# Routed experts of the first layer: routing weights through DRAM as broadcast tiles in place of a spreading product

## The chip, the cores and the metric

The kernel runs on one core of a Trainium2 chip. The metric is the device time of one execution in microseconds (us). The names of the engines follow the profile: PE is TensorE (PEld its weight loads), DVE is VectorE, ACT is ScalarE, POOL is GpSimd, SP is SyncE, which here only issues DMAs.

## The reference

Two transformer layers over 1024 tokens (2 sequences of 512) of width 256. Each layer adds attention and a mixture of experts, both computed from the same normalised input. What matters here is the mixture of the first layer:

```python
# _L0_ffn_ref; x2: 1024 x 256, LAT = 64, HID = 128, E = 16, K = 8, SCALE = 2.5
shared = x2 @ sw1.T * _sqrelu(x2 @ swg.T) @ sw2.T
xl = x2 @ Wdown.T
probas = jax.nn.sigmoid(x2 @ Wg.T)
_, idx = jax.lax.top_k(probas + biases, K)
p = jnp.take_along_axis(probas, idx, axis=-1)
p = p / p.sum(-1, keepdims=True) * SCALE
w_dense = jnp.zeros((T, E), x2.dtype).at[jnp.arange(T)[:, None], idx].add(p)
for e in range(E):
    ye = xl @ rw1[e].T * _sqrelu(xl @ rwg[e].T) @ rw2[e].T
    acc = acc + w_dense[:, e:e + 1] * ye
out = shared + acc @ Wup.T
```

Every expert is computed for every token, and the routing weight (zero for the eight experts not chosen) scales its result.

## The kernel before

The program is written engine by engine: each block (`@block.tensor`, `@block.vector`, ...) is one stream in a fixed order, and semaphores are the only tie between streams. There is no scheduler.

The first layer's attention is a software pipeline of units (a sequence and a head). After its last full round four "tail" slots (`attn_*_slot(..., GROUPS, 0..3, tail=True)`, each of steps 0 to 3) drain it, and the work of the mixture is woven between their steps: router logits, the latent `xl`, the shared expert (`mix0_shared`, `mix0_shared_prod`), the choice of experts (`mix0_choose`, `mix0_route` on DVE).

The routed experts follow. Activations stand transposed: 128 hidden units or 2 x 64 latent values on the partitions, 512 tokens of one sequence along the free axis. Step n = 2e + x treats expert e and sequence x. In a step:

- PE (`front`): the gate product into bank x (L667, L668: the high and low parts of the latent against the expert's split weights), the value product into bank 2 + x (the same two lines), and the spreading product into bank 4 + x (L671): a matrix `pick` with ones in two of its rows copies row e of the transposed weights `wT` to all 128 partitions.
- ACT (`mix0_scalar`): relu (L813) and square (L815) of the gate.
- DVE (`mix0_vector`): value times gate (L885), then that times the spread weights out of bank 4 + x (L889); every other step it copies the `pick` of the expert two ahead (L644).
- PE (`back_product`, L679) adds step n - 3 into the accumulators in banks 6 and 7.

POOL splits each expert's weights two experts ahead (`expert_split`, L636 and L640), and SP loads them (`expert_loads`, L614) into a ring of four buffers: expert e is loaded when the second back product of expert e - 4 is done. Steps 0 and 1 run ahead of the last tail slot, steps 2 to 31 after it. The stage ends with the shared expert's output product (L759), the last back products, and the up-projection (L780).

The weights get into `wT` so: DVE ends `mix0_route` with the weights `w` (tokens on partitions) and splits them (L860, L862); PE turns them in eight transposes (`mix0_turn_weights`, L730) in the third tail slot; ACT evicts them (`mix0_weights_out`, L802). Rows 32 to 127 of `wT` and `pick` are zeroed by POOL.

Of the kernel before, what the change touches and what calls it, by code (L numbers as in the profile page):

```python
# [43 lines left out]
def program(nc, a):  # L44
    with ExitStack() as ctx:
# [503 lines left out]
        def attn_loads(sp, g, first=False):  # L549
# [10 lines left out]
            if not first:  # L560
# [10 lines left out]
                    shared_out=(D,), lat_up=(D,), pick=(E0, P), route_bias=(E0,),  # L571
# [4 lines left out]
        M0 = layout(rarena, QK_R, expert=(RING, 2 * HID), pick=(RING, P), lat_hi=(TOKENS,), lat_lo=(TOKENS,))  # L576

        M0 |= layout(rarena, QK_R + V_R, skip=(QK_R,), w_split=(NT, 2 * E0), router_hi=(KC, E0), router_lo=(KC, E0),
                     down_hi=(KC, 2 * LAT), down_lo=(KC, 2 * LAT), gate_up_hi=(2, KC, HID), gate_up_lo=(2, KC, HID))

        M0 |= layout(rarena, RWORDS, skip=(QK_R + V_R + O_R,), wT=(TOKENS,))

# [8 lines left out]
        s_square, s_padded = sem("s_square"), sem("s_padded")  # L591
        s_ex_hi, s_ex_lo, s_pick = (sem(n) for n in ("s_ex_hi", "s_ex_lo", "s_pick"))
        s_front, s_relu, s_prod, s_weighted, s_hid, s_back = (sem(n) for n in (
            "s_front", "s_relu", "s_prod", "s_weighted", "s_hid", "s_back"))
        s_acc, s_out0, s_out0_added = (sem(n) for n in ("s_acc", "s_out0", "s_out0_added"))
        N_M0 = 8
# [4 lines left out]
        def mix0_loads(sp):  # L601
            for dst, name in ((B0["router"], "m0_router"), (B0["gate_up"], "m0_gate_up"),
                              (B0["shared_out"], "m0_shared_out"), (B0["down"][:, :, 0:LAT], "m0_down"),
                              (B0["down"][:, :, LAT:2 * LAT], "m0_down"), (B0["lat_up"], "m0_lat_up"),
                              (B0["pick"][0:2 * E0, :, :], "m0_pick")):
# [37 lines left out]
        def expert_pick(e, par):  # L643
            nc.vector.tensor_scalar(M0["pick"][0:2 * E0, par, :],  # L644
                                    B0["pick"][0:2 * E0, bass.ds(e, 1), :].rearrange("p o n -> p (o n)"),
                                    1.0, None, ALU.mult).then_inc(s_pick, 1)

# [11 lines left out]
        def front(pe, n, j, first=False):  # L659
# [65 lines left out]
        def mix0_turn_weights():  # L725
            nc.tensor.wait_ge(s_split0, 2)
            nc.tensor.wait_ge(s_relu, 1)
            nc.tensor.wait_ge(s_y_added, ATTN_DONE - 2)
            for t in range(NT):
                mm = nc.tensor.transpose(wT_bank[t // 4][0:2 * E0, (t % 4) * P:(t % 4 + 1) * P],  # L730
                                         f(M0["w_split"][:, t, :]), ident[:, :])
                if t % 4 == 3:
                    mm.then_inc(s_wT_ps, 1)

        def mix0_tensor(pe):
            def block_of(k, first=False, last=False):
                for j in range(BLOCK):
                    n = BLOCK * k + j
                    if j % 2 == 0:
                        pe.wait_ge(s_pick, RING * k + j // 2 + 1)  # L740
# [22 lines left out]
            pe.wait_ge(s_padded, 4)  # L763
# [35 lines left out]
        def mix0_weights_out():  # L799
            for x in range(2):  # L800
                nc.scalar.wait_ge(s_wT_ps, x + 1)
                nc.scalar.activation(M0["wT"][0:2 * E0, x * SEQ:(x + 1) * SEQ], wT_bank[x][0:2 * E0, :],  # L802
# [46 lines left out]
        def mix0_route(dve):  # L849
# [8 lines left out]
            route0(dve, nc.vector.tensor_tensor(w, chosen, total.rearrange("p (t o) -> p t o", o=1)  # L858
                                                .broadcast_to((P, NT, E0)), ALU.mult))
# [17 lines left out]
        def mix0_vector(dve):  # L877
            def block_of(k, first=False, last=False):
                for j in range(BLOCK):
# [3 lines left out]
                    if not (first and j < RING):  # L883
# [7 lines left out]
                    if not (last and j >= BLOCK - 4):  # L891
                        ahead = RING * k + j // 2 + 2
                        par = (j // 2 + 2) % RING
                        if j % 2:
                            if not (first and j < 4):
                                dve.wait_ge(s_front, 2 * ahead - 2 * (RING - 1))
                            else:
                                dve.wait_ge(s_ex_hi, ahead + 1)
                            expert_pick(ahead, par)
# [5 lines left out]
        def mix0_pool(pool):  # L905
# [3 lines left out]
            for k, part in enumerate((slice(2 * E0, LAT), slice(LAT, P))):  # L909
                nc.gpsimd.memset(f(M0["pick"][part, :, :]), 0.0).then_inc(s_padded, 1)  # L910
                pool.wait_ge(s_padded, k + 1)
            pool.wait_ge(s_score, QT * UNITS * GROUPS)
            for k, part in enumerate((slice(2 * E0, LAT), slice(LAT, P))):
                nc.gpsimd.memset(f(M0["wT"][part, :]), 0.0).then_inc(s_padded, 1)
                pool.wait_ge(s_padded, k + 3)
# [61 lines left out]
        def l1_pool_project(pool):  # L977
# [3 lines left out]
            pool.wait_ge(s_front, 2 * E0)  # L981
# [811 lines left out]
        def _(sp):  # L1793
# [23 lines left out]
        def _(pe):  # L1817
# [13 lines left out]
            for x in range(2):  # L1831
# [5 lines left out]
                if x == 1:  # L1837
# [31 lines left out]
        def _(act):  # L1869
# [13 lines left out]
            for x in range(2):  # L1883
# [3 lines left out]
                if x == 1:  # L1887
# [18 lines left out]
        def _(dve):  # L1906
# [21 lines left out]
            for e in range(2):  # L1928
                dve.wait_ge(s_ex_hi, e + 1)
                expert_pick(e, e)  # L1930
# [104 lines left out]
```

## Time and profile before

| | |
|---|---|
| median of 3 runs | 776.34 us (775.33 to 776.6) |
| the profiled execution's own time | 775.5 us |
| its span in the trace | 773.7 us |
| PE busy | 712.4 us, 92% |
| DVE busy | 476.3 us, 62% |
| ACT busy | 371.9 us, 48% |
| POOL busy | 319.6 us, 41% |
| moved by DMA | 28.09 MB, mean 36 GB/s |
| the stage of the routed experts | from 389.28 us (first gate product) to about 466 us |

Busy shares are means over stages with different limits. What counts for the change is the stretch from 376 to 466 us.

### The profile page before, as it was taken

Reading aid. Unit: us, or ns where it says so; the run is one execution under the profiler, and the core shown is the slowest. Engines: PE = TensorE matmul, PEld = TensorE weight load, DVE = VectorE, ACT = ScalarE, POOL = GpSimd, SP = SyncE. Lnnn points to the kernel's source line nnn. Section 1 sums busy time; section 2 is a strip of 40 time slices with the busy share of each in tenths; the row PEclk is TensorE's granted clock in tenths of the full one; section 3 lists DMA queues with packets and bytes.
Section 4 is the critical chain, followed back from the end, with each engine's and each line's share of the span. In section 5 each row is a group of like instructions: output and inputs, shape, how many; then the busy total and the mean of one; then the engine's idle time right before and its main releaser. Section 6 shows DMA issues by size and latency. Waiting matters only on the chain.

```text
span 773.7 us, 12908 instructions
## 1 busy us (share of the span) xinstructions
PE 712.4 (92%) x3844; PEld 547.6 (71%) x3844; DVE 476.3 (62%) x1181; ACT 371.9 (48%) x770; POOL 319.6 (41%) x403
## 2 busy tenths in 40 slices
PE   3989999999999999998989996889989887999996
PEld 2778888888888888888776665765333326677775
DVE  5567576675767576674657755985687736333333
ACT  2566465564646565562445641722666681222221
POOL 5556572467326562441423260812000002366664
PEclk9999999999999999998999997975899998999999
DMA  6101010011003000000021100252243000011111
GB/s 215 42 14 40 17 55 1 15 31 54 14 1 117 2 0 0 0 1 0 1 94 44 52 21 1 36 98 56 42 69 57 2 21 1 14 41 41 41 41 61
DMA packets 20132, 28.09 MB, mean 36 GB/s; under 512 B 5440, under 2 KB 12352, under 8 KB 20048
## 3 DMA queue, kind: packets, MB, share of 16 engines
q1 hardware_dynamic: 20080, 27.50, 13.5%
q8 instruction: 19, 0.31, 0.2%
q14 instruction: 33, 0.27, 0.1%
HBM read 20.08 MB, written 1.05 MB: 27 GB/s over the span
## 4 chain that ended last, share of the span: by engine, by line
PE 67%; DVE 13%; issue 11%; ACT 6%; DMA 1%; POOL 1%; SPq 0%; ACTq 0%; POOLq 0%; DVEq 0%
PE bank L332 12%; PE bank L1607 7%; PE bank L1655 4%; PE bank L679 4%; PE bank L1283 3%; PE bank L1303 3%; PE bank L294 3%; DVE farena L1381 3%; PE bank L263 3%; DVE bank L406 2%; ACT rarena L384 2%; PE bank L280 2%; PE bank L1271 2%; PE bank L282 2%; PE bank L281 2%
## 5 line engine op out<-in xcount | busy, mean ns | idle before, releaser
L499 POOL TENSOR_TENSOR farena<-farena,small 128x128 f32<-128x128 f32 (+3 forms) x128 | 91.4, 720 | 173.1 <-DVE small L427 170.7
L361 ACT ACTIVATE farena<-bank,small 128x128 f32<-128x128 f32 (+3 forms) x128 | 67.7, 529 | 109.4 <-DVE small L406 108.6
L1381 DVE TENSOR_REDUCE farena<-bank 128x1 f32<-128x512 f32 x128 | 80.3, 684 | 26.8 <-PE bank L1283 26.8
L332 PE MATMUL bank<-xnT_hi,rarena 128*128 128x512 f32 x256 | 83.9, 410 | 1.5 <-DVE xnT_lo L125 1.4
L1354 ACT ACTIVATE farena<-bank 128x1024 f32<-128x1024 f32 x64 | 62.6, 1021 | 35.6 <-PE bank L1271 35.4
L354 ACT ACTIVATE rarena<-bank 128x512 fp32r<-128x512 f32 (+3 forms) x128 | 55.7, 435 | 41.5 <-PE bank L294 41.2
L413 DVE TENSOR_TENSOR rarena<-bank,rarena 128x512 fp32r<-128x512 f32 (+3 forms) x128 | 62.1, 486 | 4.7 <-ACT rarena L354 4.2
L406 DVE CUSTOM_DVE_ANT_0 bank<-bank,mask 128x128 f32<-128x128 f32 (+3 forms) x128 | 62.9, 491 | 2.8 <-PE bank L310 1.9
L438 DVE SCALAR_TENSOR_TENSOR rarena<-bank,small,rarena 128x512 fp32r<-128x512 f32 x64 | 47.6, 744 | 22.6 <-ACT rarena L384 22.6
L294 PE MATMUL bank<-ident,farena 128*128 128x128 f32 x320 | 56.6, 275 | 0.0
L1763 DVE TENSOR_TENSOR farena<-bank,farena 128x512 f32<-128x512 f32 x22 | 15.2, 691 | 64.2 <-PE bank L1607 64.2
L308 PE MATMUL bank<-rarena 128*128 128x128 f32 (+3 forms) x128 | 50.2, 392 | 3.0 <-DVE rarena L438 3.0
L332 PEld LDWEIGHTS bank<-xnT_hi,rarena 128*128 128x128 f32 x256 | 46.8, 194 | 8.3 <-DVE xnT_lo L125 1.8
L1607 PE MATMUL bank<-xnT_hi,rarena 128*128 128x512 f32 x176 | 52.4, 399 | 0.0
L1283 PE MATMUL bank<-rarena 48*128 48x512 f32 x128 | 45.1, 504 | 7.9 <-DVE farena L1381 5.7
L263 PE MATMUL bank<-rarena 128*128 128x512 f32 (+3 forms) x128 | 43.8, 342 | 9.1 <-issue 5.9
L427 DVE RECIPROCAL small<-small 128x1 f32<-128x1 f32 x128 | 20.6, 161 | 47.2 <-ACT farena L361 47.2
L294 PEld LDWEIGHTS bank<-ident,farena 128*128 128x128 f32 x320 | 41.5, 143 | 9.1 <-issue 0.6
L384 ACT ACTIVATE rarena<-bank,small 128x512 fp32r<-128x512 f32 x64 | 43.9, 685 | 8.5 <-PE bank L332 8.4
L1473 POOL TENSOR_TENSOR farena<-farena 128x512 f32<-128x512 f32 x4 | 4.3, 1100 | 103.3 <-DVE farena L1464 103.3
L1553 POOL TENSOR_TENSOR rarena<-farena,scale 128x256 fp32r<-128x256 f32 x33 | 20.2, 611 | 55.7 <-PE bank L1655 28.5
L310 PE MATMUL bank<-rarena 128*128 128x128 f32 (+3 forms) x128 | 41.7, 326 | 0.0
(218 smaller groups left out, 1852.3 us busy)
## 6 DMA issues: line engine op xcount, KB each, us to landing
rarena<-rarena SPq DMA_DIRECT2D x96, 64.0 KB, 2.3
farena<-in_m_chunk SPq DMA_DIRECT2D x33, 128.0 KB, 2.0
farena<-in_w_qk SPq DMA_DIRECT2D x16, 256.0 KB, 2.6
farena<-in_m_expert SPq DMA_DIRECT2D x16, 192.0 KB, 2.4
farena<-in_w_v SPq DMA_DIRECT2D x4, 512.0 KB, 3.2
farena<-in_w_o SPq DMA_DIRECT2D x4, 512.0 KB, 3.2
X<-in_x SPq DMA_DIRECT2D x2, 512.0 KB, 4.4
out_x<-X SPq DMA_DIRECT2D x4, 256.0 KB, 2.5
```

The lines of the kernel that those rows point to most:

```text
L263: nc.tensor.matmul(out, v_hi[:, b, kt, hs], pT_hi[:, n, 0:w], start=(kt == 0), stop=False)
L294: mm = nc.tensor.transpose(pT_bank[i % 2][:, (q - i) * P:(q - i + 1) * P], prob[:, uu % 4, tri(q) + i * P:tri(q) + (i + 1) * P], ident[:, :])
L332: mm = nc.tensor.matmul(out, lhs, rhs, start=(m == 0), stop=(m == len(terms) - 1))
L361: nc.scalar.activation(prob[:, uu % 4, tri(i):tri(i) + w], score_bank[i % 2][:, 0:w], ACT.Exp, bias=neg_max[:, i:i + 1], scale=-1.0, accum ...
L384: nc.scalar.activation(out, proj_bank[n % 2][:, :], ACT.Identity, bias=bias).then_inc(s_proj_hi, 1)
L406: nc.vector.tensor_tensor_reduce(out=scores, in0=scores, in1=mask[:, SEQ - (i + 1) * P:SEQ], scale=-1.0, scalar=-ABSENT, op0=ALU.add, op1= ...
L413: nc.vector.tensor_tensor(pT_lo[:, i % 2, 0:w], pT_bank[i % 2][:, 0:w], f(pT_hi[:, i % 2, 0:w]), ALU.subtract).then_inc(s_pT_lo, 1)
L499: nc.gpsimd.tensor_tensor(p, p, row_inv[:, uu % 2, i:i + 1].broadcast_to((P, (i + 1) * P)), ALU.mult).then_inc(s_prob, 1)
L1283: nc.tensor.matmul(turn_bank("score", 2 * x + j)[:, :], pairs[rows, g % PAIR_RING, 0, i * P:(i + 1) * P], pairs[rows, g % PAIR_RING, 1, :] ...
L1354: nc.scalar.activation(L1p["pT"][:, t % PROB_RING, :, :], turned_bank[t % 2], ACT.Exp, scale=DH1 ** -0.5).then_inc(s_prob1, 1)
L1381: nc.vector.tensor_reduce(L1b["row_max"][:, q % 2, i, 2 * (n // QT % 2) + j:2 * (n // QT % 2) + j + 1], turn_bank("score", 2 * n + j), X_AXIS,
L1607: mm = nc.tensor.matmul(out, w[:, k, c * P:(c + 1) * P], v[:, c, half], start=(m == 0), stop=(m == 2 * KC + 1))
```

## The change

The weights are no longer spread by PE. They are turned unsplit, evicted by ACT into rows 0 to 15 of `N0["acc"]`, written to a DRAM tensor `routed0` (16 x 1024, 64 KB), and for each expert SP loads row e, 4 KB, broadcast to 128 partitions (512 KB) into a ring of four tiles `weights0`. DVE's second product reads that tile in place of bank 4 + x. `pick`, `wT`, `w_split`, their copies, memsets and waits are gone. The transposes and their evictions stand one tail slot earlier. POOL's `expert_split` waits for the value products of expert e - 4 where it waited for the spreading product.

```diff
+        def expert_weights(sp, e, par):
+            sp.dma_start(weights0[:, par, :], routed0[bass.ds(e, 1), :].broadcast_to((P, TOKENS))).then_inc(s_weights0[par], 16)
+
+        def mix0_weights_turn(sp):
+            sp.wait_ge(s_wT, 2)
+            sp.dma_start(routed0, N0["acc"][0:E0, :]).then_inc(s_routed0, 16)
+            sp.wait_ge(s_routed0, 16)
+            sp.wait_ge(s_score, QT * UNITS * GROUPS)
+            for e in range(RING):
+                expert_weights(sp, e, e)
...
             if not first:
-                pool.wait_ge(s_front, 2 * e - 2 * (RING - 1))
+                pool.wait_ge(s_value0, 2 * e - 2 * (RING - 1) + 2)
...
-            if not (first and j < 2):
-                pe.wait_ge(s_weighted, n - 1)
-            nc.tensor.matmul(bank[4 + x][:, :], M0["pick"][:, par, :], M0["wT"][:, half],
-                             start=True, stop=True).then_inc(s_front, 1)
...
-            nc.vector.tensor_copy(M0["w_split"][:, :, 0:E0], w).then_inc(s_split0, 1)
-            dve.wait_ge(s_split0, 1)
-            nc.vector.tensor_tensor(M0["w_split"][:, :, E0:2 * E0], w, f(M0["w_split"][:, :, 0:E0]),
-                                    ALU.subtract).then_inc(s_split0, 1)
...
-                    dve.wait_ge(s_front, n + 1)
                     dve.wait_ge(s_prod, n + 3)
-                    nc.vector.tensor_tensor(G0["prod"][:, j % RING, :], bank[4 + j % 2][:, :], G0["prod"][:, j % RING, :],
-                                            ALU.mult).then_inc(s_weighted, 1)
...
+                    if j % 2 == 0:
+                        dve.wait_ge(s_weights0[j // 2], 16 * k + 16)
+                    nc.vector.tensor_tensor(G0["prod"][:, j % RING, :], weights0[:, j // 2, (j % 2) * SEQ:(j % 2 + 1) * SEQ],
+                                            G0["prod"][:, j % RING, :], ALU.mult).then_inc(s_weighted, 1)
...
             for e in range(RING):
                 expert_loads(sp, e, e, first=True)
+            mix0_weights_turn(sp)
             l1_loads(sp)
             with sp.Fori(1, E0 // RING) as k:
                 for par in range(RING):
                     expert_loads(sp, RING * k + par, par)
+                    expert_weights(sp, RING * k + par, par)
...
-                if x == 1:
+                if x == 0:
                     mix0_turn_weights()
```

PE's stream at the third tail slot, before (L718 is the shared expert, L294 the attention's transposes, L263 to L265 its value products, L730 the transposes of the weights):

```order
L718 MATMUL bank<-xnT_hi,rarena 128x512 x2
L294 MATMUL bank<-ident,farena 128x128 x2
L263 MATMUL bank<-rarena 128x384
L264 MATMUL bank<-rarena 128x384
L265 MATMUL bank<-rarena 128x384
L730 MATMUL bank<-ident,rarena 32x128 x8
L294 MATMUL bank<-ident,farena 128x128
L263 MATMUL bank<-rarena 128x256
```

The changed kernel's PE stream at the second tail slot, where the transposes are L735 and the shared expert is L723:

```order
L723 MATMUL bank<-xnT_hi,rarena 128x512 x2
L294 MATMUL bank<-ident,farena 128x128 x2
L263 MATMUL bank<-rarena 128x384
L264 MATMUL bank<-rarena 128x384
L265 MATMUL bank<-rarena 128x384
L735 MATMUL bank<-ident,farena 16x128 x8
L294 MATMUL bank<-ident,farena 128x128
L263 MATMUL bank<-rarena 128x256
L264 MATMUL bank<-rarena 128x256
L265 MATMUL bank<-rarena 128x256
L294 MATMUL bank<-ident,farena 128x128 x4
L263 MATMUL bank<-rarena 128x128
```

The eight transposes stand 22 rows earlier, ahead of the last step of the second tail slot; behind them in that slot only the attention's work follows.

PE's stream in a step of the loop, before (gate, value, spreading, back product):

```order
L667 MATMUL bank<-rarena 128x512
L668 MATMUL bank<-rarena 128x512
L667 MATMUL bank<-rarena 128x512
L668 MATMUL bank<-rarena 128x512
L671 MATMUL bank<-rarena 128x512
L679 MATMUL bank<-farena 128x512
```

And in the changed kernel, where the front products are L676 and L677 and the back product is L684:

```order
L676 MATMUL bank<-rarena 128x512
L677 MATMUL bank<-rarena 128x512
L676 MATMUL bank<-rarena 128x512
L677 MATMUL bank<-rarena 128x512
L683 REGISTER_ALU
L684 MATMUL bank<-farena 128x512
```

The spreading product is gone and nothing takes its place on PE.

SP's stream in the changed kernel (a piece of the difference, L616 the first four experts' loads, L626 the weights' way out, L621 the broadcast loads, L952 the first load of the second layer):

```order
+L616 DMA farena<-in_m_expert 128x384 x4
+L626 DMA routed<-farena 16x1024
+L621 DMA rarena<-routed 128x1024 x4
+L952 DMA farena<-in_l_w 128x1536
```

One small write to DRAM and four broadcast loads now stand between the first four experts' loads and the second layer's; later each expert's load is followed by one broadcast load.

## Rows read from the trace of the kernel before

**Rows 1.** The head of the profile page.

```profile
span 773.7 us, 12908 instructions
```

**Rows 2.** Windows: busy time (x instructions) of each engine, granted clock, DMA share, GB/s.

```profile
389.00:466.00 77.00, 75.85 (x296) 51.92 (x297) 49.29 (x81) 40.70 (x67) 30.78 (x38) 1.00 0.17 53
```

**Rows 3.** Chain that ended last, one step of the loop: start us, us, what.

```profile
425.68 0.86 PE bank L679 x2
426.54 0.23 PE bank L667
...
427.47 0.23 PE bank L671
```

**Rows 4.** The same chain, first and last back product at the loop's pace.

```profile
401.44 0.86 PE bank L679 x2
...
457.98 1.72 PE bank L679 x4
```

**Rows 5.** Timeline of one step: start us, us, engine line, [idle before <-releaser].

```profile
429.06 0.60 ACT L813 ACTIVATE farena<-bank 128x512 f32<-128x512 f32 x1 [0.68 <-PE bank L668]
...
429.69 0.63 ACT L815 ACTIVATE farena<-farena 128x512 f32<-128x512 f32 x1
...
430.53 0.69 DVE L885 TENSOR_TENSOR farena<-bank,farena 128x512 f32<-128x512 f32 x1 [0.46 <-ACT farena L815]
...
431.33 0.69 DVE L889 TENSOR_TENSOR farena<-bank,farena 128x512 f32<-128x512 f32 x1
```

**Rows 6.** Timeline of the tail slots around the turned weights.

```profile
380.05 0.39 PE L263 MATMUL bank<-rarena 128*128 128x256 f32 x1 [1.13 <-DVE rarena L413]
...
386.13 1.03 PE L730 MATMUL bank<-ident,rarena 128*32 128x128 f32 x8
...
386.76 1.06 ACT L802 ACTIVATE rarena<-bank 32x512 fp32r<-32x512 f32 x2 [0.58 <-PE bank L730]
...
387.74 0.25 ACT L354 ACTIVATE rarena<-bank 128x128 fp32r<-128x128 f32 x1
...
388.23 0.68 DVE L874 TENSOR_TENSOR farena<-bank,farena 128x512 f32<-128x512 f32 x1
...
389.28 0.47 PE L667 MATMUL bank<-rarena 128*128 128x512 f32 x1 [0.36 <-DVE farena L874]
```

**Rows 7.** Timeline of DVE beside POOL in `mix0_route`.

```profile
376.36 0.74 POOL L640 TENSOR_TENSOR rarena<-farena,rarena 64x256 fp32r<-64x256 f32 x1
...
376.54 0.70 DVE L853 TENSOR_TENSOR farena<-farena 128x128 f32<-128x128 f32 x1
...
377.28 0.29 DVE L854 TENSOR_TENSOR farena<-farena 128x128 f32<-128x128 f32 x1
```

**Rows 8.** Groups of DVE by shape: busy us, mean ns | idle before.

```profile
L1010 DVE TENSOR_TENSOR rarena<-farena,rarena 128x512 fp32r<-128x512 f32 x4 | 2.7, 675 | 0.0
```

**Rows 9.** Timelines of SP and POOL: an expert's load and split.

```profile
404.49 20.52 SPq L614 DMA_DIRECT2D farena<-in_m_expert  x6
...
406.90 0.61 POOL L636 TENSOR_TENSOR rarena<-farena,scale 128x256 fp32r<-128x256 f32 x1 [13.72 <-issue]
407.59 0.73 POOL L640 TENSOR_TENSOR rarena<-farena,rarena 64x256 fp32r<-64x256 f32 x1
```

**Rows 10.** DMA issues: KB each, median us from issue to landing.

```profile
farena<-in_m_chunk SPq DMA_DIRECT2D x33, 128.0 KB, 2.0
...
farena<-in_m_expert SPq DMA_DIRECT2D x16, 192.0 KB, 2.4
farena<-in_w_v SPq DMA_DIRECT2D x4, 512.0 KB, 3.2
...
bo_row<-in_b_o SPq DMA_DIRECT2D x1, 128.0 KB, 4.2
...
scale<-in_scale SPq DMA_DIRECT2D x1, 1.0 KB, 4.0
```

**Rows 11.** Window of the second layer's loads; the two last columns are DMA share and GB/s.

```profile
392.00:394.00 2.00, 2.00 (x19) 2.00 (x18) 1.79 (x4) 0.44 (x1) 1.10 (x2) 1.00 0.96 374
```

More of the change, by code:

```diff
@@ L570, in program @@
         B0 = layout(farena, FWORDS, skip=(ATTN_F,), router=(KC, E0), down=(KC, 2 * LAT), gate_up=(2, KC, HID),
-                    shared_out=(D,), lat_up=(D,), pick=(E0, P), route_bias=(E0,),
+                    shared_out=(D,), lat_up=(D,), route_bias=(E0,),
                     expert=(RING, 2 * HID + 2 * LAT), e=(NT, E0), p=(NT, E0), b=(NT, E0), left=(NT, E0),
@@ L575, in program @@
         QK_R, V_R, O_R = 2 * GROUP * 2 * KC * P, 2 * KC * GROUP * P, 2 * GROUP * D
-        M0 = layout(rarena, QK_R, expert=(RING, 2 * HID), pick=(RING, P), lat_hi=(TOKENS,), lat_lo=(TOKENS,))
-        M0 |= layout(rarena, QK_R + V_R, skip=(QK_R,), w_split=(NT, 2 * E0), router_hi=(KC, E0), router_lo=(KC, E0),
+        M0 = layout(rarena, QK_R, expert=(RING, 2 * HID), lat_hi=(TOKENS,), lat_lo=(TOKENS,))
+        M0 |= layout(rarena, QK_R + V_R, skip=(QK_R,), router_hi=(KC, E0), router_lo=(KC, E0),
                      down_hi=(KC, 2 * LAT), down_lo=(KC, 2 * LAT), gate_up_hi=(2, KC, HID), gate_up_lo=(2, KC, HID))
-        M0 |= layout(rarena, RWORDS, skip=(QK_R + V_R + O_R,), wT=(TOKENS,))
+        weights0 = f(layout(rarena, RWORDS, skip=(QK_R + V_R + O_R,), weights=(RING, TOKENS))["weights"])
+        routed0 = nc.dram_tensor("routed0", [E0, TOKENS], F32).ap()
+        s_routed0 = sem("s_routed0")
+        s_weights0 = [sem(f"s_weights0_{k}") for k in range(RING)]
         N0 = layout(farena, ATTN_F, shared_hid=(TOKENS,), acc=(TOKENS,), shared_gate=(2, SEQ), shared_prod=(2, SEQ))
@@ L590, in program @@
         s_ex_raw = [sem(f"s_ex_raw{i}") for i in range(RING)]
[L591 to L594, printed above, removed]
+        s_square = sem("s_square")
+        s_ex_hi, s_ex_lo = sem("s_ex_hi"), sem("s_ex_lo")
+        s_relu, s_prod, s_weighted, s_hid, s_back = (sem(n) for n in (
+            "s_relu", "s_prod", "s_weighted", "s_hid", "s_back"))
         s_acc, s_out0, s_out0_added = (sem(n) for n in ("s_acc", "s_out0", "s_out0_added"))
-        N_M0 = 8
+        N_M0 = 7
         def mix0_loads(sp):
@@ L603, in mix0_loads @@
                               (B0["shared_out"], "m0_shared_out"), (B0["down"][:, :, 0:LAT], "m0_down"),
-                              (B0["down"][:, :, LAT:2 * LAT], "m0_down"), (B0["lat_up"], "m0_lat_up"),
-                              (B0["pick"][0:2 * E0, :, :], "m0_pick")):
+                              (B0["down"][:, :, LAT:2 * LAT], "m0_down"), (B0["lat_up"], "m0_lat_up")):
                 sp.dma_start(dst, a[name]).then_inc(s_m0_raw, 16)
@@ L641, in expert_split @@
             pool.wait_ge(s_ex_lo, e + 1)
[L643 to L646, printed above, removed]
         BLOCK = 2 * RING
@@ L725, in mix0_turn_weights @@
         def mix0_turn_weights():
-            nc.tensor.wait_ge(s_split0, 2)
+            nc.tensor.wait_ge(s_split0, 1)
             nc.tensor.wait_ge(s_relu, 1)
@@ L729, in mix0_turn_weights @@
             for t in range(NT):
-                mm = nc.tensor.transpose(wT_bank[t // 4][0:2 * E0, (t % 4) * P:(t % 4 + 1) * P],
-                                         f(M0["w_split"][:, t, :]), ident[:, :])
+                mm = nc.tensor.transpose(wT_bank[t // 4][0:E0, (t % 4) * P:(t % 4 + 1) * P],
+                                         B0["w"][:, t, :], ident[:, :])
                 if t % 4 == 3:
@@ L886, in block_of @@
                                             ALU.mult).then_inc(s_prod, 1)
-                    dve.wait_ge(s_front, n + 1)
                     dve.wait_ge(s_prod, n + 3)
-                    nc.vector.tensor_tensor(G0["prod"][:, j % RING, :], bank[4 + j % 2][:, :], G0["prod"][:, j % RING, :],
-                                            ALU.mult).then_inc(s_weighted, 1)
[L891 to L899, printed above, removed]
+                    if j % 2 == 0:
+                        dve.wait_ge(s_weights0[j // 2], 16 * k + 16)
+                    nc.vector.tensor_tensor(G0["prod"][:, j % RING, :], weights0[:, j // 2, (j % 2) * SEQ:(j % 2 + 1) * SEQ],
+                                            G0["prod"][:, j % RING, :], ALU.mult).then_inc(s_weighted, 1)
                     if first and j == 1:
@@ L908, in mix0_pool @@
                 expert_split(pool, e, e, first=True)
[L909 to L915, printed above, removed]
             for x in range(2):
@@ L980, in l1_pool_project @@
             nc.gpsimd.memset(f(R1["pairs"][:, :, 1, :]), 1.0).then_inc(s_ones, 1)
-            pool.wait_ge(s_front, 2 * E0)
+            pool.wait_ge(s_value0, 2 * E0 + 2)
             for w in range(3):
@@ L1886, in _ @@
                 attn_scalar_slot(act, GROUPS, 1 + x, tail=True, steps=(2,))
-                if x == 1:
+                if x == 0:
                     mix0_weights_out()
@@ L1927, in _ @@
             attn_vector_slot(dve, GROUPS, 2, tail=True, steps=(1,))
-            for e in range(2):
-                dve.wait_ge(s_ex_hi, e + 1)
-                expert_pick(e, e)
             attn_vector_slot(dve, GROUPS, 2, tail=True, steps=(2, 3))
```

9 lines of the change are left out of this document (3 added, 6 removed).

## The prediction

> **What bounds the kernel now.** I began with the page's head for the span, 773.7 us [rows 1], then read the windows over the routed experts. From 389 to 466 us PE is busy for 75.85 of 77 us at the full granted clock, the other engines for 49 us or less, and the DMA engines for a share of 0.17 [rows 2]. The chain of work says whether that busy PE sets the pace: through the loop it is made of PE's pieces alone. One step is a back product of 0.86 us and five pieces of 0.23 us, four for the front products and one for the spreading product, 2.02 us from one back product to the next [rows 3]. The first back product at that pace stands at 401.44 and the last at 457.98 [rows 4]: 56.54 us, 28 steps of 2.02. So a PE instruction taken out of the step is worth its slot, provided that nothing else fills the step.
>
> The timeline of a step says how near the others are. ACT takes 0.60 and 0.63 us, DVE 0.69 and 0.69 us with 0.11 us between the two [rows 5]. The gate product of that step has its slot at 428.56: the back product before it starts one step after 425.68, at 427.70, and lasts 0.86. Measured from there, relu starts at +0.50, value times gate ends at +2.66, the weighted product starts at +2.77 and ends at +3.46.
>
> **The spreading product goes.** (2.02 - 0.86)/5 = 0.232 us in each of 32 steps: 7.4 us, if PE still sets the pace at a step of 1.79 us. For that every loop through another engine must be shorter:
> - ACT: 0.60 + 0.63 and 0.03 between, 1.26 us a step.
> - DVE: value times gate 0.69, gap 0.11, and the weighted product, now from SBUF twice instead of once from PSUM. The trace has the same shape and kind at 0.675 us [rows 8]. 1.48 us a step. The copies of `pick` go as well.
> - Bank of the value: step n + 2 writes it at 2 x 1.79 + 0.46 = +4.04, value times gate is done at +2.66. Back product: the third step after has its slot at 3 x 1.79 + 0.93 = +6.30, the weighted product ends at +3.46.
>
> **DVE against POOL.** The new product reads SBUF twice, and POOL splits weights beside it. In `mix0_route` a DVE product of two SBUF tiles took 0.70 us while POOL ran L640 (376.36 to 377.10), and the next of the same shape, after it, 0.29 us [rows 7]: it waited, rather than ran slower, and ended 0.14 us after POOL. [...] What it costs here, from rows: POOL's two splits take 0.61 and 0.73 us [rows 9] for each expert, that is each two steps. If a weighted product has to wait for one of them, at most 0.73 us, the other split fits into the 0.80 us of the next value product and its gap. So a pair of steps costs DVE at most 2 x 1.48 + 0.73 = 3.69 us against PE's 3.58, and mostly less; the leads above (1.4 and 2.8 us) carry such delays. I take nothing in the loop. Once it counts: in steps 0 and 1, ahead of the last tail slot, POOL's splits run on from its shared product, the weighted product of step 0 falls beside one, and DVE's addition to X, which PE waits for there, comes right behind. I take 0.25 us of loss, between 0 and 0.73.
>
> **The transposes move.** In the third tail slot they stand in the path: PE spends eight slots on them, ACT evicts 0.58 us after they start, and L354, which carries the attention on, starts at 387.74, right behind the two evictions; DVE's L874 and the first gate product at 389.28 follow from it [rows 6]. Without them the single attention transpose stands at 386.13, and 0.27 us of it and 0.05 later, at 386.45, ACT could start L354: 1.29 us earlier. In the second tail slot PE is idle for 1.13 us before L263, waiting for DVE [rows 6], and DVE's two splits of `w` are gone from that place, so the transposes (0.87 us of slots) fit about there; but ACT's 1.06 us of evictions now delay the next L354, and I count 0.25 us for that. Net gain 1.04 us. The bounds are 1.29 (all hidden) and about 0 (the evictions cost there what they cost before).
>
> **The way through DRAM.** The evictions end near 380.5. The small write is like a load of its size or above, 2.0 to 2.4 us [rows 10], then four broadcasts are issued, the first landing 3.2 us later by the 512 KB load of the same 4 KB rows: about 386.5, with the first weighted product at about 391. The cover is 4.5 us. The four together (2.1 MB) at 374 GB/s [rows 11] take 5.6 us; expert 1's is wanted only after the tail slot, near 397. The second layer's loads queue behind them on SP and in the DMA engines; they are not wanted before the loop's end.
>
> In the loop: a load of 192 KB lands in 2.4 us and one of 512 KB in 3.2 [rows 10]. The broadcast of expert e leaves with the expert's own load when the second step of expert e - 4 is added. From there it is three steps to its gate product and 2.77 us to its weighted product: 3 x 1.79 + 2.77 = 8.1 us, against 0.2 + 0.8 for two issues and 3.2: 4 us of cover. In throughput, 704 KB for an expert in 3.58 us is 201 GB/s, where 374 GB/s were moved [rows 11]. What the trace doesn't show plainly is a broadcast from one row. The nearest is `bo_row`, 128 KB out of one 1 KB row: 4.2 us, but 1 KB issued before it in the same burst needed 4.0 [rows 10]. Bounds: 128 KB in (4.2 - 1.6) us, where 1.6 is the fixed part of a landing (2.0 less 128 KB at the 328 GB/s that the 128 KB and 512 KB loads differ by), is 50 GB/s; the top is 374. I take 328, by the 512 KB load, whose rows into SBUF are of the same length, and since the 0.2 us between the two of the burst leave room for it.
>
> [...]
>
> **The supply of split weights.** An expert's load was issued at 404.49, POOL began at 406.90 and ended at 408.32 [rows 9], about 4.1 us after the back product with the hand-overs. PE wants it three steps later: 6.06 us now, 5.37 then. The lead falls from 1.9 to 1.25 us, and a weighted product ahead of POOL may take 0.68 of it. Enough, with 0.6 us to spare.
>
> **Sum.** 7.42 + 1.04 - 0.25 = 8.2 us. The profiled execution's own 775.5 us becomes 767.3 (its span 765.5); it stands 0.8 below the median 776.34, which becomes 768.1. This case's own range is 766.2 to 769.8: the transposes' bounds, the lock's, and about 0.7 for what shifts behind the stage.
>
> **Rivals.**
> - Late weights of the experts (0.13): the broadcasts lengthen the landing of the expert loads they share the queue with, or POOL loses to DVE each time. The lead of 0.6 us decides. One us more on each landing costs 0.4 us on each of 12 experts, 4.8 us: 773; half of that, 771. Against it: the queue is idle most of the time. For it: an expert's load follows a broadcast 3.58 us before.
> - Slow broadcasts (0.11, the other side): all twelve in the loop are paced by DMA. An expert costs 0.6 us for its 192 KB and 512 KB at the broadcast's rate. It begins to bite below 524/(3.58 - 0.6) = 176 GB/s, and the kernel is slower than before where 12 experts lose 8.2 us, 0.68 each: below 143 GB/s. At 100 GB/s it is 12 x 2.3 = 27 us, about 795; at the bound of 50, 12 x 7.5 = 90 us, 858. DVE's queue would stand at the weighted product, and PE behind it. [...]
> - DVE becomes the bound (0.04): both splits hold a weighted product up in every pair, 2 x 1.48 + 0.61 + 0.73 = 4.30 us against 4.04 now. About as before or 1 us more, 776. Against it: the second split fits under a value product.
> - PE's slot was cover only (0.04): another loop sets 2.02 us and the step doesn't shrink; only the transposes' 1.0 us stays, 775.3. Against it: the sums above, all under 1.79.
> - The forecast: 0.68.
>
> **The numbers.** A measurement of this kernel tells about 0.2%, 1.6 us, from no change. Faster by more: the forecast and late weights, 0.81. Within: DVE as the bound and PE's slot as cover, together 0.08. Slower: slow broadcasts, 0.11. The range of 766.0 to 773.0 holds the forecast and nearly all of the late weights.
>
> **What would show it.** Back products 1.79 us apart on the chain, all of it PE; DVE's weighted product at 0.675 us, and some at up to 1.4; first gate product near 388.2; broadcasts landing in 3 to 4 us; DVE never waiting for `routed0`; a DMA share near 0.6 in the loop. Wrong would be: DVE idle before the weighted product with a DMA as the releaser, POOL's split ending less than 0.1 us before its gate product, or PE idle before gate products.

## The result, and the profile after

The changed kernel takes 765.0 us (median of 4, 763.6 to 767.3) against 776.5 (median of 4): a ratio of 0.986, interval 0.984 to 0.988. It was forecast faster and is faster, but it lies below both ranges given, 766.2 to 769.8 for the forecast's own case and 766.0 to 773.0 over all. The profiled execution has a span of 761.7 us and a time of its own of 763.6, the shortest of the four; that of before had 775.5 in all.

The head of the page after:

```profile
span 761.7 us, 12818 instructions
```

The stage of the routed experts after, as a window (busy time of PE, PEld, DVE, ACT, POOL, then granted clock, DMA share, GB/s); it answers to [rows 2]:

```profile
386.00:456.00 70.00, 68.81 (x265) 46.49 (x268) 48.61 (x67) 41.27 (x68) 34.99 (x38) 1.00 0.46 158
```

PE still fills the stage, 69.8 us from the first gate product to the second norm, where it was 77.3. The chain of work in a step, against [rows 3]:

```profile
420.68 0.86 PE bank L684 x2
421.54 0.23 PE bank L676
421.77 0.23 PE bank L677
422.00 0.24 PE bank L676
422.23 0.23 PE bank L677
422.46 0.86 PE bank L684 x2
```

Four pieces instead of five, 1.78 us from one back product to the next instead of 2.02. The timeline of the same step, against [rows 5]:

```profile
418.48 0.60 ACT L816 ACTIVATE farena<-bank 128x512 f32<-128x512 f32 x1 [0.53 <-PE bank L677]
...
419.11 0.63 ACT L818 ACTIVATE farena<-farena 128x512 f32<-128x512 f32 x1
...
419.93 0.69 DVE L884 TENSOR_TENSOR farena<-bank,farena 128x512 f32<-128x512 f32 x1 [0.34 <-PE bank L684]
...
420.66 0.69 DVE L889 TENSOR_TENSOR farena<-rarena,farena 128x512 f32<-128x512 f32 x1
```

ACT, DVE and the two hand-overs fit into the shorter step, as summed. DVE and POOL exclude each other as [rows 7] suggested, here in step 0 ahead of the last tail slot:

```profile
388.76 0.61 POOL L651 TENSOR_TENSOR rarena<-farena,scale 128x256 fp32r<-128x256 f32 x1
...
388.94 0.97 DVE L889 TENSOR_TENSOR farena<-rarena,farena 128x512 f32<-128x512 f32 x1
...
389.45 1.07 POOL L655 TENSOR_TENSOR rarena<-farena,rarena 64x256 fp32r<-64x256 f32 x1
```

DVE waited for L651 (0.97 instead of 0.69), then POOL for DVE (1.07 instead of 0.73). DMA, by issue: KB, median us to landing:

```profile
rarena<-routed SPq DMA_DIRECT2D x16, 512.0 KB, 3.8
...
farena<-in_m_expert SPq DMA_DIRECT2D x16, 192.0 KB, 2.7
...
routed<-farena SPq DMA_DIRECT2D x1, 64.0 KB, 1.9
```

The write landed in 1.9 us, a broadcast in 3.8, the experts' loads in 2.7 where they took 2.4 [rows 10]. The way in, by the timeline (it answers to [rows 6]; L735 are the transposes, L805 the evictions, L626 the write, L621 the four broadcasts):

```profile
377.11 1.04 PE L735 MATMUL bank<-ident,farena 128*16 128x128 f32 x8
...
377.75 1.06 ACT L805 ACTIVATE farena<-bank 16x512 f32<-16x512 f32 x2 [0.81 <-PE bank L735]
...
378.84 0.36 SPq L626 DMA_DIRECT2D routed<-farena  x1
...
380.79 1.78 SPq L621 DMA_DIRECT2D rarena<-routed  x4
...
386.18 0.47 PE L676 MATMUL bank<-rarena 128*128 128x512 f32 x1 [0.25 <-DVE farena L873]
```

The first gate product stands 3.1 us earlier than before. But DVE's first step of the choice of experts (L853, now L856) already stands 1.7 us earlier, and ahead of it the change takes away only one load and moves some tiles to other addresses. So the kernel was cut at three places, and every profile of the study read so: **A** from the start to that instruction, **B** from there to the first gate product, **C** to DVE's first addition of the second norm, **D** to the end, in us. The last column is how long after the beginning of D the granted clock falls from 1.00. Each value can be off by 0.1 us. The rows below "after, third" are the experiments, which the next section explains.

| kernel | span | A | B | C | D | clock falls after |
|---|---|---|---|---|---|---|
| before | 773.7 | 376.5 | 12.8 | 77.3 | 307.1 | 5.8 |
| before again | 772.4 | 373.9 | 12.8 | 77.4 | 308.3 | 6.7 |
| after | 761.7 | 374.8 | 11.4 | 69.8 | 305.7 | 7.9 |
| after again | 762.3 | 374.4 | 11.3 | 71.0 | 305.6 | 7.8 |
| after, third | 762.0 | 374.8 | 11.4 | 69.9 | 305.9 | 7.2 |
| dummy product | 770.3 | 375.5 | 11.4 | 77.4 | 306.0 | 7.6 |
| transposes late | 770.4 | 376.3 | 11.7 | 74.0 | 308.4 | 6.7 |
| before, transposes early | 772.5 | 374.7 | 12.5 | 77.3 | 308.0 | 6.4 |
| no exclusion | 763.9 | 375.5 | 11.4 | 69.8 | 307.2 | 5.5 |
| double DMA | 769.6 | 375.5 | 11.4 | 75.8 | 306.9 | 5.1 |
| PE kept busy | 763.5 | 376.3 | 11.4 | 70.5 | 305.3 | never |
| splits kept | 763.3 | 374.5 | 12.0 | 69.9 | 306.9 | 7.8 |
| 4 more products | 762.0 | 374.3 | 11.4 | 70.6 | 305.7 | 7.7 |
| 8 more products | 767.3 | 376.6 | 11.2 | 71.6 | 307.9 | 6.3 |

### The profile page after: what moved, and what is told of

It reads as the page before. It is cut to its first block, busy times and chain, and to the rows that moved or that the text cites. A ratio compares the mean times of both kernels' runs of the same rounds, so it can differ in the third digit from the quotient of the medians.

```text
span 761.7 us, 12818 instructions
## 1 busy us (share of the span) xinstructions
PE 700.8 (92%) x3809; PEld 539.1 (71%) x3812; DVE 473.1 (62%) x1163; ACT 371.1 (49%) x770; POOL 320.9 (42%) x399
## 4 chain that ended last, share of the span: by engine, by line
PE 59%; issue 13%; DVE 11%; POOL 8%; ACT 5%; DMA 1%; SPq 1%; POOLq 0%; DVEq 0%; ACTq 0%
PE bank L332 8%; PE bank L1591 7%; PE bank L1639 5%; PE bank L684 4%; PE bank L1287 3%; PE bank L1267 3%; DVE farena L1365 3%; PE bank L294 2%; DVE bank L406 2%; PE bank L263 2%; PE bank L1255 2%; PE bank L676 2%; ACT rarena L384 2%; PE bank L677 2%; POOL farena L499 2%
## 5 line engine op out<-in xcount | busy, mean ns | idle before, releaser
L294 PE MATMUL bank<-ident,farena 128*128 128x128 f32 x320 | 56.5, 275 | 0.0
L263 PE MATMUL bank<-rarena 128*128 128x512 f32 (+3 forms) x128 | 43.4, 339 | 7.1 <-issue 4.9
L294 PEld LDWEIGHTS bank<-ident,farena 128*128 128x128 f32 x320 | 41.3, 142 | 8.9 <-issue 0.2
```

The lines of the kernel that those rows point to most:

```text
L263: nc.tensor.matmul(out, v_hi[:, b, kt, hs], pT_hi[:, n, 0:w], start=(kt == 0), stop=False)
L294: mm = nc.tensor.transpose(pT_bank[i % 2][:, (q - i) * P:(q - i + 1) * P], prob[:, uu % 4, tri(q) + i * P:tri(q) + (i + 1) * P], ident[:, :])
```

## The experiments

Theory: the stretches B and C are the change's own, 8.2 us by the sum; what the first measurement has above it is TensorE's granted clock in A and D, which falls at other times from one execution to the next. The expectations call this theory C (not the stretch C), and for the clock behind the second norm theory P. Rival: the change has a fixed effect outside its own stage (theory S, later Q: the falls are fixed by the kernel). Or the parts of the sum are wrong; these are tried one by one. The runs were made in three groups, each with the kernel before beside it: "beside it" means the same group.

**The kernel before once more.** No edit.

> The kernel before once more, as a control. Every theory: same time as before (ratio 1.000 within 0.2%). Theory C (the 3.3 us beyond the sum are TensorE's granted clock, which falls in other stretches from one execution to the next): its profile differs from the first profile of the same kernel by 1 to 2 us in stretches that no change touches, with other stretches at a clock of 0.5. Rival S (the surplus is a fixed effect of the change on stages outside the one changed): the first 355 us and the stages behind 466 us take the same time as in the first profile to 0.3 us.

Ratio 0.999 (0.998 to 1.000), 774.6 us, median of 11. B and C repeat to 0.1 us, A is 2.6 us shorter and D 1.2 longer. The window over the tail slots of the two profiles, first before, then before again (clock in the third column from the end):

```profile
355.00:380.00 25.00, 21.68 (x122) 18.68 (x121) 14.74 (x60) 8.77 (x22) 8.21 (x12) 0.86 0.00 1
```

```profile
355.00:380.00 25.00, 21.31 (x125) 18.33 (x126) 15.46 (x61) 9.88 (x24) 8.46 (x12) 0.93 0.00 1
```

And the window 40 to 60 us of the two:

```profile
40.00:60.00 20.00, 18.06 (x91) 15.36 (x92) 13.55 (x43) 12.32 (x35) 9.88 (x12) 0.91 0.01 3
```

```profile
40.00:60.00 20.00, 18.29 (x102) 15.51 (x103) 14.18 (x45) 12.56 (x34) 10.21 (x13) 1.00 0.00 0
```

The windows hold nearly the same work, not exactly, since the second profile runs ahead. The start times tell it more exactly: both profiles have the same 1181 DVE instructions in the same order. The second is ahead by 0.6 us at 44 us, by 1.3 at 50, by 1.2 still at 365, by 2.5 at 370 and by 2.6 at the end of C. Of the 2.6 us, 2.0 are won in two places, each right behind a fall of the granted clock to its lower level that only the first profile has (at 42 and at 367 us): it is 0.50 there from 43 to 45 us and from 367 to 369, where the second profile has 1.00. That is theory C, and against S as far as A goes.

The executions that were only timed say the same. Of 23 executions of the kernel before on one chip (beside "transposes early"), the five with the lowest mean granted clock, 0.955, average 776.4 us, and the four with the highest, 0.960 and 0.962, average 773.8. In the group of this control the difference is smaller, 775.2 at 0.957 (14 executions) and 774.6 at 0.960 (3).

**The changed kernel once more, twice.** No edit; the second with the last group of runs.

> The changed kernel once more, as a control with more rounds. Theory C: the gain over before shrinks from 11.5 towards the 8.9 us that the two profiles show in the changed stretch (767 to 768 us), and the two profiles of it differ by 1 us or more outside that stretch. Rival S: again 11 to 12 us, 765 us, and the profile repeats to 0.3 us from stage to stage.

> The changed kernel a third time, for the number of executions and for one more profile. Over nine profiles so far the stretch from the second norm to the end takes 305.6 to 308.4 us, and it goes with how long after the norm's begin the granted clock falls: 5.1 to 5.8 us after it gives 307, 6.4 to 6.7 gives 308 to 308.4, 7.6 to 7.9 gives 305.6 to 306. Theory P (when it falls is chance, and differs between executions of one kernel): this profile may fall in another of the three classes than 7.8 and 7.9, and obeys the same table. Rival Q (it is fixed by the kernel): 7.8 again.

Ratios 0.988 (0.987 to 0.990) and 0.989 (0.987 to 0.991); medians 765.3 against 775.2 (9.9 us) and 766.7 against 775.0 (8.2 us). The three comparisons give 11.5, 9.9 and 8.2 us: the first was the largest. The changed kernel's single executions lie between 763.6 and 768.0. The first of these controls came out nearer to the rival S than to theory C: 765.3 us and not 767 or more, and profiles that agree outside the stretch C to 0.4 us. The third profile is 7.2 in the last column, where the expectation knew classes of 6.4 to 6.7 and of 7.6 to 7.9; its D of 305.9 goes with the second. It doesn't decide between P and Q. Against Q speak the two profiles of the kernel before (5.8 and 6.7, D 307.1 and 308.3) and the experiment "no exclusion", whose PE stream is that of the changed kernel (5.5 and 307.2).

C of the second profile (after again) is 1.2 us longer than of the others. Its chain shows why: one expert's load landed after 3.8 us, POOL's split waited for it and then for DVE (1.12 instead of 0.61), and PE for POOL:

```profile
430.82 0.87 PE bank L684 x2
...
431.95 3.84 DMA farena<-in_m_expert
...
436.02 1.12 POOL rarena L651
...
437.21 0.73 POOL rarena L655
...
439.20 0.86 PE bank L684 x2
```

That is the rival "late weights", once in 12 experts.

**A dummy product in PE's step.**

```diff
                 nc.tensor.matmul(out[:, :], lhs, M0["lat_lo"][:, half], start=False, stop=True).then_inc(done, 1)
+                if w == 1:
+                    nc.tensor.matmul(bank[4 + x][:, :], lhs, M0["lat_hi"][:, half], start=True, stop=True)
```

> The changed kernel with one more product of 128x512 in each of the 32 steps on PE, between the gate and the value product, into bank 4 or 5, which nobody reads. If the slot on PE is what the removal gave back, steps are 2.02 us apart again and the time is 7.4 us above the changed kernel (about 772.5). If instead DVE or ACT set the step before, the steps stay near 1.8 us and the time within 1 us of the changed kernel.

773.7 us (median of 12), ratio to before 0.999 (0.998 to 1.001). C is 77.4 us, as before the change. Its chain in a step:

```profile
421.24 0.86 PE bank L686 x2
...
422.56 0.23 PE bank L679
...
423.25 0.86 PE bank L686 x2
```

2.01 us again. The gain of C is the slot on PE and nothing else: everything else of the change is in this kernel. The time is less clear than the profile: it is 8.4 us above the changed kernel beside it, where 7.4 were expected, and the 1.4 us that B still gives back do not show in the ratio (0.998 would be expected, at the edge of its interval). This kernel's executions scatter from 770.9 to 778.3 us, more than any other's but for one odd execution with twice the DMA, and no run says why.

**The transposes back in the third tail slot.**

```diff
-                if x == 0:
+                if x == 1:
                     mix0_turn_weights()
...
-                if x == 0:
+                if x == 1:
                     mix0_weights_out()
```

> The changed kernel with the eight transposes and their evictions back in the third tail slot. By my sum the first gate product comes 1.04 us later (and the way through DRAM has only some 2 us from the evictions to the first weighted product, while it needs 2.3 for the write and 3.8 for the first broadcast: DVE waits about 3 us there, PE's output product behind it up to 3). So 768 to 769.5 us. The rival, that the place of the transposes is worth nothing: the same time as the changed kernel, 765.

767.7 us (median of 6), 2.3 above the changed kernel's 765.3 beside it, with 768 to 769.5 expected. The parts are not those that I had expected: B is 11.7, only 0.3 above the changed kernel, and C is 74.0, 4.2 above. But the profiled execution is the slowest of the six, 772.2, and its C holds three things. The chain shows the first, the way through DRAM uncovered:

```profile
386.73 1.93 DMA routed<-farena
388.68 4.29 DMA rarena<-routed
393.13 0.55 issue
393.67 0.69 DVE farena L884
394.39 0.69 DVE farena L889
395.08 0.61 DVE X L450
```

From the first gate product to DVE's addition to X it is 7.0 us here and 5.1 in the changed kernel: 2.0 us for the wait. Behind it the granted clock fell, after PE had stood nearly idle from 393 to 395.8:

```profile
397.00:400.00 3.00, 3.00 (x17) 3.00 (x16) 0.00 (x0) 0.00 (x0) 0.00 (x0) 0.51 1.03 386
```

PE's output products, 0.12 us each on the chain of the changed kernel, took 0.21: another 1.5 us, which no other profile has in B or C. And one expert's load landed late and held PE up for about 0.5. So the early place is worth 0.3 us for itself and 2.0 as cover for the write and the first broadcast; together that is the 2.3 of the medians.

**The kernel before with the transposes early.** The same edit the other way, in the kernel before.

> The kernel before with only the transposes and their evictions moved to the second tail slot; the split of the weights and the spreading product stay. By my sum for the move, less the two DVE splits that now stay in the way there (0.9 us): 0.1 to 1.0 us faster than before. If the 1.5 us between the kernel before and the one with a dummy product are all the move's, 1.5 us faster.

Ratio 1.000 (0.999 to 1.001), B 12.5 against 12.8. The expected 0.1 to 1.0 us is 0.3 in the profile and not to be told from nothing in the time. In the second tail slot PE now waits for DVE's second split:

```profile
377.64 0.29 DVE L862 TENSOR_TENSOR rarena<-farena,rarena 128x128 fp32r<-128x128 f32 x1
...
377.99 1.05 PE L730 MATMUL bank<-ident,rarena 128*32 128x128 f32 x8 [1.05 <-DVE rarena L862]
```

**The changed kernel with DVE's splits kept.**

```diff
+            dve.wait_ge(s_split0, 1)
+            nc.vector.tensor_copy(M0["w_split"][:, :, 0:E0], w).then_inc(s_split0, 1)
+            dve.wait_ge(s_split0, 2)
+            nc.vector.tensor_tensor(M0["w_split"][:, :, E0:2 * E0], w, f(M0["w_split"][:, :, 0:E0]),
+                                    ALU.subtract).then_inc(s_split0, 1)
...
-            nc.tensor.wait_ge(s_split0, 1)
+            nc.tensor.wait_ge(s_split0, 3)
```

> The changed kernel with DVE's two splits of the weights kept in front of the early transposes (their results unused). The way from the choice of experts to the first gate product took 12.8 us before, 12.45 with the move alone, 11.7 with the transposes late but without the splits, 11.4 in the changed kernel. If the splits are what this stretch gave back: 12.3 to 12.5 us and the whole kernel 0.9 us slower than the changed one. If the move is: 11.4 to 11.6 and the same time.

B is 12.0, of the 1.4 us that B gave back 0.6; the time, 766.3 (median of 4), does not tell it from the changed kernel. Between the two expectations, nearer the first: the splits carry about half of B's gain, the place of the transposes 0.3, and the rest, 0.5, is not taken apart (POOL's memsets and the copies of `pick` went too). The 0.9 us that the first expectation had for the whole kernel do not show.

**No exclusion of DVE and POOL.** The routing weights are left out of the products here.

```diff
-                    nc.vector.tensor_tensor(G0["prod"][:, j % RING, :], weights0[:, j // 2, (j % 2) * SEQ:(j % 2 + 1) * SEQ],
+                    nc.vector.tensor_tensor(G0["prod"][:, j % RING, :], bank[4 + j % 2][:, :],
```

> The changed kernel with the weighted product reading bank 4 or 5 instead of the broadcast tile (the routing weights are left out; the broadcasts are still loaded and waited for), so that DVE and POOL no longer exclude each other. My forecast took the exclusion as free in the loop: within 0.5 us of the changed kernel, 765.1. If POOL's splits, held up by DVE, are what makes PE wait now and then: 0.5 to 1.5 us faster.

765.4 us (median of 6), C 69.8, the same as the changed kernel's. The groups of DVE and POOL over the loop, 400 to 450 us, in the changed kernel:

```profile
L889 DVE TENSOR_TENSOR farena<-rarena,farena 128x512 f32<-128x512 f32 x28 | 21.7, 773 | 1.1
...
L651 POOL TENSOR_TENSOR rarena<-farena,scale 128x256 fp32r<-128x256 f32 x12 | 10.5, 876 | 33.1 <-issue 17.1 <-DMA farena<-in_m_expert 9.8 <-PE bank L677 6.3
```

and here:

```profile
L889 DVE TENSOR_TENSOR farena<-bank,farena 128x512 f32<-128x512 f32 x29 | 20.1, 692 | 1.2
...
L651 POOL TENSOR_TENSOR rarena<-farena,scale 128x256 fp32r<-128x256 f32 x12 | 7.4, 614 | 36.7 <-issue 17.9 <-DMA farena<-in_m_expert 10.3 <-PE bank L677 8.5
```

The exclusion costs DVE 0.08 us a product and POOL 0.26 us a split, and the kernel nothing.

**Twice the DMA.**

```diff
                     expert_weights(sp, RING * k + par, par)
+                    sp.dma_start(junk0[bass.ds(RING * k + par, 1), :, :].rearrange("o p n -> (o p) n"),
+                                 routed0[bass.ds(RING * k + par, 1), :].broadcast_to((P, TOKENS))).then_inc(s_routed0, 16)
```

> The changed kernel with a second broadcast of the same 512 KB per expert in the loop, into DRAM that nobody reads: 1.2 MB an expert, 344 GB/s at a step of 1.78 us. If cover is as large as computed (4 us for the tiles, 0.6 us for the expert loads), the tiles stay in time but the expert loads, queued behind the extra 512 KB, come 1 us or more late each: 3 to 12 us slower than the changed kernel. If DMA has room left: the same within 1 us.

773.9 us (median of 12, one of them at 1323 us, which is not in the ratio), 8.6 above the changed kernel's 765.3 of another group: within the 3 to 12 expected, C 75.8. The DMA engines in the loop, first the changed kernel, then this one:

```profile
405.00:440.00 35.00, 35.00 (x119) 22.09 (x118) 27.95 (x40) 23.88 (x40) 16.12 (x20) 1.00 0.62 207
```

```profile
405.00:440.00 35.00, 32.22 (x106) 18.95 (x105) 25.51 (x36) 21.35 (x36) 12.50 (x17) 1.00 0.95 310
```

The broadcasts landed in 4.8 us and the experts' loads in 3.6; what PE waited for was POOL's split, seven times and 4.0 us in all:

```profile
PE bank L677 <- POOL rarena L656: 4.0, 7, 1.0
```

That is 4.0 of the 6.0 us by which C grew; the rest is not taken apart. So DMA has room, but not for twice as much, and the experts' own loads are what gives way first, as the sums of cover said.

**PE kept busy through the second norm.**

```diff
             mix0_tensor(pe)
+            for _ in range(28):
+                nc.tensor.matmul(bank[4][:, :], zeros_bf[:, 0:P], zeros_bf[:, 0:SEQ], start=True, stop=True)
             norm_tensor(pe, 1, 0)
```

> The changed kernel with 28 products of zeros (128x512, bf16, about 6 us) on PE behind the stage, where PE now sits idle for 7 us in the second norm and the granted clock falls to 0.5 for 7 to 10 us. If that fall costs the projections of the second layer what the profiles suggest, and how long it lasts is what differs between executions: 2 to 4 us faster than the changed kernel, clock 1.00 through that stretch, and less scatter. If the stretch is bound by DVE and POOL anyway: the same within 0.5 us.

765.9 us (median of 6): no gain. The clock did stay up (the changed kernel first, then this one):

```profile
460.00:485.00 25.00, 20.07 (x100) 16.71 (x100) 19.20 (x40) 10.89 (x20) 10.31 (x8) 0.86 0.01 1
```

```profile
460.00:485.00 25.00, 23.38 (x127) 17.68 (x127) 20.46 (x48) 10.99 (x21) 9.60 (x8) 1.00 0.00 1
```

and D is the shortest of all profiles, 305.3, but by 0.3 us, not by 2 to 4. C is 0.7 us longer here than in the changed kernel, 0.5 of it a wait of PE for one of POOL's splits, which the products of zeros behind the stage don't touch. The clock fell again further on, from 489 us: 46 us of D are at the lower level here, 49 in the changed kernel. The expectation was wrong: to hold the clock through the norm gave at most 0.3 us.

**Four and eight more products of zeros ahead of the up-projection.** The same line as above with 4 or 8, behind the last back product.

> The changed kernel with 4 products of zeros (0.92 us in all) on PE ahead of the stage's up-projection, on the path. If the phase of the clock's falls is chance (P): 0.9 us slower, median and all. If it is fixed by what stands ahead (Q), the stretch behind moves from one class of the table to another and the time changes by 0.9 plus up to 2.5, or less than 0.

> The changed kernel with 8 such products (1.86 us). P: 1.9 us slower. Q: 1.9 plus or minus up to 2.5, and not twice what four products cost.

765.6 and 767.7 us (medians of 6, intervals of the ratios 0.987 to 0.991 and 0.988 to 0.992). Their means, 766.1 and 767.8, stand 0.6 and 2.3 above the mean of the 13 executions of the changed kernel, 765.5; their C grew by 0.8 and 1.8. That is P's 0.9 and 1.9 within the scatter. The profile with eight products did move to another class (6.3 and 307.9, and its A is the longest, 376.6), as Q allows, but it is one of the slowest of its six executions, 769.1; in the medians and means there is no jump.

## Why the prediction was wrong

The sign and the mechanism held, the range did not. The step that failed is the last one, the range: it gives "about 0.7 for what shifts behind the stage" and nothing for what shifts ahead of it, where the profiles of unchanged stretches differ by 3.1 and 2.7 us. By the prediction's own steps:

- **The spreading product, 7.42 us.** C gave back 7.5 (77.3 to 69.8), in the changed kernel's second profile 6.4. The dummy product took it all away again. Right, and so were the loops through ACT and DVE: nothing else came to set the pace. DVE's product took 0.693 us (median), not 0.675, and up to 1.17 in the loop.
- **DVE against POOL, 0 in the loop and 0.25 in step 0.** In the loop nothing, shown: DVE's weighted product took 0.77 us on the mean and POOL's first split 0.88, and with one input of the product in PSUM 0.69 and 0.61, at the same C. So the value product, with its one input in PSUM, left POOL its split, as I had taken it. In step 0 DVE was held up 0.28 us; the kernel without the exclusion has the same C to 0.1 us, so even that was not on the path. I subtracted 0.25 us too much.
- **The transposes, 1.04 us.** The term came out at 1.4 (B), and for another reason: the move alone gives 0.3; with the transposes late and the rest of the change in place it is 1.1 (12.8 to 11.7), 0.6 of it for DVE's two splits. I had used PE's wait of 1.13 us for DVE [rows 6] as cover for the transposes, and counted nothing for the splits behind which PE waited; in the changed kernel that wait is 0.30 us. The move's other worth is the cover of the way through DRAM, which I had given as 4.5 us of slack and not priced: without it the first product waits, 2.0 us.
- **The way through DRAM.** 1.9 us for the write, 3.8 for a broadcast where I had 3.2, and DVE never waited for one in the changed kernel. 512 KB in 3.8 us are 138 GB/s out of one 4 KB row, and with a second broadcast of the same row beside it 310 GB/s were moved in all. The rival "slow broadcasts" didn't come: a broadcast took 0.6 us longer than I had, and no run shows the loop paced by the reads of one row. That a late one stops DVE at the weighted product, and PE behind it, is seen once, with the transposes late: the first broadcast landed after 4.29 us, DVE waited 2.29 us for it ahead of the product, and PE 2.85 us for DVE (0.88 in the changed kernel).
- **Late weights.** The lead of 0.6 us was real and thin: POOL's split cost C 1.2 us in one profile of three of the changed kernel and hardly anything in the others; of the kernels with an edit, two show such a wait once, about 0.5 us each (transposes late, PE kept busy), and twice the DMA shows seven.
- **The value before.** I started from 776.34 us, a median of three. The later groups have 775.2 (23 executions), 775.4 (23) and 775.0 (11): against these it is 1.1 to 1.4 us high, and so is the forecast of 768.1. Whether by chance or by the chip, no run tells.
- **The range.** B and C in sum gave 8.9, 7.8 and 8.8 us in the three profiles of the changed kernel against 90.1 us before, near the 8.2; with 8.9 the forecast would have been 767.4, still inside. What the range left out is A, for which it has no term, and most of D: A runs from 373.9 to 376.6 us and D from 305.3 to 308.4 over the 14 profiles, in instructions that hardly differ, 2.7 us where I had nothing and 3.1 us where I had 0.7. A median of four executions can be off by a microsecond for that, and the first comparison's 11.5 us had 2 to 3 in it that the others, 9.9 and 8.2, had less of or not at all. The range isn't the sum of its terms either: 0.25, 0.25 and 0.7 below the forecast give 766.9, and 1.04, 0.48 and 0.7 above it 770.3.

How A and D follow the clock: summed over A, the traces show about 3 us at the lower level in the two profiles with an A of 373.9 and 374.4 (before again, after again), 7 us in those of 374.3 to 375.5, and 10 us in those of 375.5 to 376.6. Summed over D, it is 45.7 to 52.9 us where D is 305.3 to 306.0, and 53.3 to 59.2 us where D is 306.9 to 308.4. The last column of the table sorts D in a finer way: a fall after 5.1 to 5.8 us goes with 306.9 to 307.2; after 6.3 to 6.7, with 307.9 to 308.4; after 7.2 to 7.9, with 305.6 to 306.0, with one exception (splits kept, 306.9). The two profiles of the kernel before differ in it, so it is no property of the program alone.

What stays open: whether all of the surplus is chance. Weighting the three ratios by their intervals, 0.988, the gain is 9.4 us, give or take 0.8, and B and C explain 8.5. D was 305.6 to 305.9 in all three profiles of the changed kernel and 307.1 to 308.3 in the three with the old C and B; the dummy product (old C, 306.0) and the one without the exclusion (new C, 307.2) speak against a fixed shift, but 14 profiles do not exclude a part of a microsecond. Nor does any run show why the clock falls in one execution and not in another.

No version tried beats the changed kernel.

## What to carry to other kernels

On a stage that one engine fills end to end, an instruction taken from each step is worth its whole slot on that engine (here 32 slots of 0.23 us gave 7.5), as long as every loop through the other engines, hand-overs included, stays under the new step; a dummy in its place shows it in one run (C was 77.4 us again). A wait found beside a moved step is not cover for it until it is clear whether the change also removes what was waited for. And before a range is given, look at how much the unchanged parts differ between two profiles of the same kernel (here 2.6 us in A, more than every uncertain term of the sum), and take the starting value from more than three executions.

## What the runs showed of the hardware

- 512 KB broadcast from one 4 KB row of DRAM lands in 3.8 us (median of 16; 4.0 and 3.9 in the other two profiles of the changed kernel), against 3.2 for a plain load of that size (`in_w_v`); the changed kernel's loop moved 207 GB/s at a DMA share of 0.62, and the one with twice the DMA 310 at 0.95.
- In step 0 of the changed kernel a VectorE product with both inputs in SBUF waited for a GpSimd one that reads SBUF, 0.97 instead of 0.69 us, and the next GpSimd one for it, 1.07 instead of 0.73. From 400 to 450 us the two kinds took 773 and 876 ns on the mean, and 692 and 614 where one VectorE input was in PSUM.
- The granted clock of one program (the kernel before), from 355 to 380 us, was 0.86 in one execution and 0.93 in another, and from 40 to 60 us 0.91 and 1.00. Two such falls put 2.0 us between the two profiles.
- In the kernel with the transposes late, PE ran nothing from 393 to 395.8 us and had a granted clock of 0.51 from 397 to 400; its output products took 0.21 instead of 0.12 us there.
- Holding the clock at 1.00 through the second norm gained at most 0.3 us (a D of 305.3 against 305.6 to 305.9), though over the 25 us from 460 it was 0.86 in the changed kernel.
